# Which engine makes the low parts of the pair weights: all on VectorE instead of a share on GpSimd

## The chip, the cores and the metric

One NeuronCore of a Trainium2 chip. The metric is the device time of one execution in microseconds (us), the median of the runs. The profile is one further execution of the same kernel.

## The reference

512 samples each pick one row from each of 32 tables (64 wide, float32). For each of the 496 pairs of fields (i, j) a 64x64 matrix `w` gives one number, z = e_i · w · e_j. The z and 16 dense features go through three dense layers to one output per sample:

```
p = e[:, ids_x, :];  q = e[:, ids_y, :]
pw = einsum('bpi,pij->bpj', p, w)
z  = einsum('bpj,bpj->bp', pw, q)
h  = concatenate([z, dense_ctx], axis=1)
h  = relu(h @ W_top1 + b_top1);  h = relu(h @ W_top2 + b_top2)
y  = h @ W_top3
```

## The kernel before

The fields are taken in 16 pairs m = 0 to 15 (fields 2m and 2m+1). For each m GpSimd issues eight indirect DMAs (line 413), one for each of four tiles of 128 samples and each of the two fields; they read table rows into `gathered`, a ring of four m. TensorE then transposes the four tiles into one of four PSUM `slots` (line 607; the step "fields m"). ScalarE copies that slot to `e_pairs`, `pair_part` and `e_parts` (lines 441 to 446), VectorE subtracts what the shorter float32r form holds and leaves the low part in `pair_part` (line 510; the step "lows m"), and ScalarE puts that in the other halves of `e_parts` (lines 452, 454).

`w` arrives by SyncE's queue in `raw`. It is used in chunks of up to four rows i for one m (64 chunks; `chunks_of(m)` of them for each m). For each chunk ScalarE makes the high part `w_high` (line 465), and then one subtraction, `low_part` (line 346), makes `w_low = raw - w_high`, 128x512 elements (128x256 for a chunk of two rows). Both lie in rings of four chunks. This is the step "weights". The engine that runs the subtraction is chosen by `by_pool`: VectorE for m below `POOL_SPLITS_FROM`, GpSimd from there on. On GpSimd it stands in the same queue as the gathers, on VectorE in the same queue as the products. TensorE waits for it through a semaphore of its own for each engine.

A block (m, i), for i below 2m, is the work on two fields j with one i: TensorE multiplies the 128x128 weights, high and low part, with `e_parts` into a slot (line 631), VectorE multiplies the slot with `e_pairs` into `products`, a ring of eight (line 538), and TensorE sums each product over the partitions (line 581); it does so for up to four blocks together, which is a group of eight records in the profile, behind the fourth block after them. There are 240 blocks. A diagonal step for each m handles the pair inside m (lines 618, 529). TensorE needs a free slot before each fields, diagonal and block step. Behind all of it come the dense layers (lines 639, 643, 671).

All engines follow one list of steps, `STEPS = schedule()`. `schedule()` is a planner: it keeps three clocks (`pool`, `tensor`, `vector`) and decides where in the list each gather, each split of weights and each fields step goes. Its costs are constants: a gather costs 1 on the clock of GpSimd (written out in line 119), a subtraction there `POOL_SPLIT = 1.2`, a block 0.66, a diagonal 0.41, transposes 0.45, a step of VectorE 0.58, and a gather lands `LANDING = 2.5` after it. A fields step is placed when its gathers have landed by the planner's clocks, or when three blocks are left before it is needed. In the list it has a fixed place: TensorE, which works strictly in order, waits there (line 606) for the real gathers of that m. GpSimd waits before the first gather of an m until fields m-4 has been transposed (line 115).

Of the kernel before, what the change touches and what calls it, by code (L numbers as in the profile page):

```python
# [41 lines left out]
MS = FIELDS // 2  # L42
# [4 lines left out]
SLOTS = 4  # L47
PRODUCT_RING = 8
GATHER_RING = 4
POOL_SPLITS_FROM = 8  # L50
SUM_LAG = 4

POOL_SPLIT = 1.2
# [36 lines left out]
def schedule():  # L90
# [21 lines left out]
    def gather_until(limit):  # L112

        nonlocal pool, gathered
        while gathered < len(gathers) and gathers[gathered][0] < taken + GATHER_RING and pool < limit:
            steps.append(("gather", *gathers[gathered]))
            if gathers[gathered][0] >= GATHER_RING:
                pool = max(pool, taken_at[gathers[gathered][0] - GATHER_RING])
            pool += 1
            landed[gathers[gathered][0]] = pool + LANDING  # L120
            gathered += 1
# [7 lines left out]
    def split_chunk():  # L129
        nonlocal pool, split  # L130
        if split < len(chunks):
            if chunks[split][0] >= POOL_SPLITS_FROM:
                gather_until(tensor)
# [67 lines left out]
def dlrm_tower(nc, dense_ctx, ids, tables, W_top1, b_top1, W_top2, b_top2, W_top3, w, out):  # L201
# [22 lines left out]
    def by_pool(step):  # L224
        return step[0] == "weights" and chunks[step[1]][0] >= POOL_SPLITS_FROM

# [469 lines left out]
```

## Time and profile before

| | us |
|---|---|
| median of 3 runs | 288.74 |
| lowest and highest | 284.9, 289.76 |
| span of the profiled execution | 287.1 |
| TensorE busy | 241.4 |
| VectorE busy | 187.8 |
| GpSimd busy | 186.8 |
| ScalarE busy | 98.7 |

The span runs from the first to the last instruction of the profiled execution; it is 1.6 us below the median. In the rows, PE is TensorE, PEld its weight loads, DVE VectorE, ACT ScalarE, POOL GpSimd. What stands in brackets behind an instruction is the engine's idle time before it and what ended it. "issue" is time in which the engine waited for nothing that the profile shows. Issue of DMAs by GpSimd counts as busy here, with some 0.3 us between them.

### The profile page before, as it was taken

The page shows a single profiled execution, that of the slowest core. Times are in us where ns is not written, and L with a number is a line of the kernel's source. Part 1 is how long each engine was busy: PE and PEld are TensorE (multiplying, and loading weights), DVE is VectorE, ACT ScalarE, POOL GpSimd, SP SyncE. Part 2 cuts the span into 40 slices and gives each one's busy share as a digit, 9 for nine tenths or more (in the row PEclk, how much of TensorE's full clock was granted, in tenths as well). Part 3 has the DMA queues.
Part 4 walks back from the last instruction along what each step waited for, and adds up shares of the span by engine and source line. Part 5 has one row for each costly group of instructions (what it writes and reads, how often), then busy time and mean ns, then how long its engine had stood idle before and what let it go on. Part 6 is the DMA issues. An engine that isn't in the chain of part 4 may idle for free.

```text
span 287.1 us, 3671 instructions
## 1 busy us (share of the span) xinstructions
PE 241.4 (84%) x1160; PEld 122.4 (43%) x1160; DVE 187.8 (65%) x305; ACT 98.7 (34%) x175; POOL 186.8 (65%) x181
## 2 busy tenths in 40 slices
PE   5221447597698599999999999999999999999995
PEld 2010324244344354555455445544554555553441
DVE  1131243587799668898788787989888788783021
ACT  2063155155256244416253261633415112200011
POOL 4777777777777788797987969898973533400000
PEclk9999999889999989999999999999999999999999
DMA  4574273127625662277534675200062000000000
GB/s 60 114 154 111 46 170 73 29 53 167 140 62 135 144 150 53 49 162 164 124 65 106 149 165 131 49 20 18 18 170 54 10 2 0 0 2 0 0 0 0
DMA packets 47298, 22.37 MB, mean 78 GB/s; under 512 B 42412, under 2 KB 42928, under 8 KB 47280
## 3 DMA queue, kind: packets, MB, share of 16 engines
q1 hardware_dynamic: 41584, 17.91, 27.5%
q0 software_dynamic: 4096, 4.20, 8.1%
q10 hardware_dynamic: 1600, 0.04, 0.3%
q8 instruction: 9, 0.15, 0.2%
q14 instruction: 9, 0.07, 0.1%
HBM read 14.78 MB, written 0.00 MB: 51 GB/s over the span
## 4 chain that ended last, share of the span: by engine, by line
PE 53%; POOL 30%; issue 9%; DMA 4%; ACT 3%; DVE 1%
PE slots L631 28%; POOL gathered L413 27%; PE z_ps L581 15%; PE slots L639 5%; DMA gathered<-in_tbl,ids_sb 4%; POOL w_low L346 3%; PE z_ps L643 2%; PE slots L607 1%; PE slots L618 1%; DMA ids_sb<-in_ids 1%; ACT w_high L465 0%; ACT e_parts L454 0%; ACT e_parts L452 0%; ACT e_pairs L441 0%; ACT pair_part L442 0%
## 5 line engine op out<-in xcount | busy, mean ns | idle before, releaser
L538 DVE TENSOR_TENSOR products<-slots,e_pairs 128x512 f32<-128x512 f32 x240 | 152.3, 683 | 43.1 <-PE slots L631 41.0
L413 POOL DMA_INDIRECT gathered<-in_tbl,ids_sb x128 | 126.4, 987 | 35.1 <-issue 32.6
L631 PE MATMUL slots<-e_parts,w_high 128*128 128x512 f32 x240 | 103.7, 432 | 0.1
L631 PE MATMUL slots<-e_parts,w_low 128*128 128x512 f32 x240 | 96.2, 401 | 0.0
L346 POOL TENSOR_TENSOR w_low<-raw,w_high 128x512 fp32r<-128x512 f32 (+1 forms) x48 | 59.9, 1250 | 27.5 <-ACT w_high L465 26.9
L631 PEld LDWEIGHTS slots<-e_parts,w_high 128*128 128x128 f32 x240 | 46.8, 195 | 56.0 <-issue 35.2
L465 ACT ACTIVATE w_high<-raw 128x512 fp32r<-128x512 f32 (+1 forms) x64 | 38.1, 603 | 93.0 <-PE slots L631 85.2
L581 PE MATMUL z_ps<-products,selector 128*32 128x512 f32 x480 | 69.7, 620 | 0.0
L631 PEld LDWEIGHTS slots<-e_parts,w_low 128*128 128x128 f32 x240 | 46.5, 194 | 7.5
L607 PE MATMUL slots<-identity,gathered 128*128 128x128 f32 x64 | 16.3, 330 | 28.4 <-DMA gathered<-in_tbl,ids_sb 28.4
L441 ACT ACTIVATE e_pairs<-slots 128x512 f32<-128x512 f32 x16 | 9.6, 598 | 55.3 <-PE slots L607 55.3
L607 PEld LDWEIGHTS slots<-identity,gathered 128*128 128x128 f32 x64 | 9.3, 155 | 37.3 <-DMA gathered<-in_tbl,ids_sb 33.9
L581 PEld LDWEIGHTS z_ps<-products,selector 128*32 128x32 f32 x480 | 10.2, 109 | 24.2 <-issue 17.4
L529 DVE TENSOR_TENSOR d_products<-slots,e_pairs 64x512 f32<-64x512 f32 x16 | 11.1, 694 | 12.7 <-PE slots L618 12.4
L618 PE MATMUL slots<-e_parts,d_high 128*128 128x512 f32 x16 | 8.4, 526 | 10.6 <-ACT e_parts L454 10.6
L510 DVE TENSOR_TENSOR pair_part<-e_pairs,pair_part 128x512 fp32r<-128x512 f32 x16 | 11.5, 721 | 6.0 <-ACT pair_part L442 6.0
L346 DVE TENSOR_TENSOR w_low<-raw,w_high 128x512 fp32r<-128x512 f32 (+1 forms) x16 | 9.8, 617 | 8.0 <-ACT w_high L465 8.0
L639 PE MATMUL slots<-raw 128*128 128x512 f32 x32 | 14.2, 595 | 0.0
L618 PEld LDWEIGHTS slots<-e_parts,d_high 128*128 128x128 f32 x16 | 3.3, 206 | 18.6 <-ACT e_parts L454 14.1
L546 DVE TENSOR_SCALAR raw<-slots,b_sb 128x512 f32<-128x512 f32 x2 | 1.5, 751 | 14.1 <-PE slots L639 14.1
L452 ACT ACTIVATE e_parts<-pair_part 64x512 fp32r<-64x512 f32 x16 | 10.0, 622 | 1.5 <-DVE pair_part L510 1.3
L454 ACT ACTIVATE e_parts<-pair_part 64x512 fp32r<-64x512 f32 x15 | 9.4, 630 | 0.2
(35 smaller groups left out, 86.4 us busy)
## 6 DMA issues: line engine op xcount, KB each, us to landing
raw<-in_L_rec_w SPq DMA_DIRECT2D x112, 64.0 KB, 2.5
raw<-raw SPq DMA_DIRECT2D x28, 256.0 KB, 3.0
gathered<-in_tbl,ids_sb POOLq DMA_INDIRECT x128, 2.6
raw<-in_L_rec_w SPq DMA_DIRECT2D x16, 48.0 KB
raw<-in_L_rec_w SPq DMA_DIRECT2D x16, 32.0 KB
raw<-in_W_top SPq DMA_DIRECT2D x1, 512.0 KB
raw<-in_L_rec_w SPq DMA_DIRECT2D x16, 16.0 KB
raw<-in_W_top SPq DMA_DIRECT2D x16, 2.0 KB
```

Source lines behind the costliest of these rows:

```text
L346: return engine.tensor_tensor(low, src, high, ALU.subtract)
L413: pool.indirect_dma_start(out=gathered[:, m % GATHER_RING, t, f, :], out_offset=None, in_=tables[2 * m + f], in_offset=bass.IndirectOffset ...
L452: last = nc.scalar.activation(e_parts[64:128, 2 * m, :], pair_part[0:64, :], ACT.Copy)
L465: nc.scalar.activation(w_high[:, c % SPLIT_RING, 0:rows, :].rearrange("p i (j l) -> p i j l", j=2), src, ACT.Copy).then_inc(w_high_ready, 1)
L510: nc.vector.tensor_tensor(pair_part[:], e_pairs[:, m, :], pair_part[:].bitcast(F32), ALU.subtract).then_inc(pair_split, 1)
L529: nc.vector.tensor_tensor(d_products[half:half + 64, m // 2 % 2, :], slots[64:128, n % SLOTS, :], e_pairs[64:128, m, :], ALU.mult).then_in ...
L538: nc.vector.tensor_tensor(products[:, q % PRODUCT_RING, :], slots[:, n % SLOTS, :], e_pairs[:, m, :], ALU.mult).then_inc(products_ready, 1)
L581: return nc.tensor.matmul(z_ps[32 * quadrant:32 * quadrant + 32, t, :], selector[:, 31 - r:63 - r], of, start=False, stop=last, skip_group ...
L607: last = nc.tensor.transpose(slots[:, n % SLOTS, P * t:P * t + P], gathered[:, m % GATHER_RING, t, :, :].rearrange("p f k -> p (f k)"), id ...
L618: last = nc.tensor.matmul(slots[:, n % SLOTS, :], weights[:, m // 2 % 2, m % 2, :, :].rearrange("p c l -> p (c l)"), e_parts[:, 2 * m, :], ...
L631: last = nc.tensor.matmul(slots[:, n % SLOTS, :], weights[:, c % SPLIT_RING, i % 4, :], e_parts[:, i, :], start=part == 0, stop=part == 1)
L639: return nc.tensor.matmul(slots[:, (FILLS + n) % SLOTS, :], w1_sb[:, k, P * n:P * n + P], z_sb[:, k, :], start=k == 0, stop=k == 3, skip_g ...
```

## The change

One constant. `MS` is 16, so no chunk has m of 16 or more: `by_pool` is never true, and all 64 subtractions run on VectorE. Before, the 48 chunks of m = 8 to 15 had theirs on GpSimd, 16 ran on VectorE.

```
--- before.py
+++ after.py
@@ -47,7 +47,7 @@
 SLOTS = 4
 PRODUCT_RING = 8
 GATHER_RING = 4
-POOL_SPLITS_FROM = 8
+POOL_SPLITS_FROM = MS
 SUM_LAG = 4
 
 POOL_SPLIT = 1.2
```

The same constant is read in the planner, `split_chunk()` (line 132): a subtraction on GpSimd advances the planner's clock of GpSimd, one on VectorE that of VectorE. So the list of steps changes too. With either constant the planner's rules give these places, as the number of blocks that stand ahead of a fields step in the list:

| fields | 8 | 9 | 10 | 11 | 12 | 13 | 14 | 15 |
|---|---|---|---|---|---|---|---|---|
| before | 44 | 58 | 78 | 100 | 120 | 142 | 162 | 182 |
| after | 44 | 54 | 63 | 73 | 83 | 92 | 102 | 112 |

Up to chunk 15 (the last of m = 7) both lists are the same. The order of the blocks and of the chunks among themselves is unchanged throughout: a chunk is split behind every fourth block, three chunks ahead. Behind fields 15, in its new place, 128 blocks and 30 splits (chunks 34 to 63) are left; between fields 8 and fields 15 there are 18 (chunks 16 to 33).

## Rows read from the trace of the kernel before

**Rows 1.** Page, part 1: busy us, share of the span, instructions of each engine.

```profile
PE 241.4 (84%) x1160; PEld 122.4 (43%) x1160; DVE 187.8 (65%) x305; ACT 98.7 (34%) x175; POOL 186.8 (65%) x181
```

**Rows 2.** Page, part 4: the chain that ended last, shares by line.

```profile
PE slots L631 28%; POOL gathered L413 27%; PE z_ps L581 15%; PE slots L639 5%; DMA gathered<-in_tbl,ids_sb 4%; POOL w_low L346 3%; PE z_ps L643 2%; PE slots L607 1%; PE slots L618 1%; DMA ids_sb<-in_ids 1%; ACT w_high L465 0%; ACT e_parts L454 0%; ACT e_parts L452 0%; ACT e_pairs L441 0%; ACT pair_part L442 0%
```

**Rows 3.** Windows by stage: window, length, busy us per engine (count), clock, DMA, GB/s.

```profile
0.00:98.65 98.65, 56.98 (x245) 29.11 (x246) 49.85 (x87) 38.54 (x70) 73.63 (x79) 0.98 0.49 103
98.65:164.05 65.40, 64.48 (x332) 33.68 (x333) 53.65 (x86) 26.04 (x46) 54.59 (x52) 0.97 0.53 112
164.05:260.70 96.65, 96.52 (x506) 50.28 (x507) 81.05 (x128) 31.22 (x54) 58.54 (x52) 1.00 0.22 50
```

**Rows 4.** Timeline, TensorE: start, us, transposes (fields 8, 10, 12), idle before.

```profile
98.65 0.33 PE L607 MATMUL slots<-identity,gathered 128*128 128x128 f32 x1 [3.03 <-DMA gathered<-in_tbl,ids_sb]
...
128.85 0.33 PE L607 MATMUL slots<-identity,gathered 128*128 128x128 f32 x1 [0.23 <-DMA gathered<-in_tbl,ids_sb]
...
164.05 0.33 PE L607 MATMUL slots<-identity,gathered 128*128 128x128 f32 x1 [0.69 <-DMA gathered<-in_tbl,ids_sb]
```

**Rows 5.** Windows for line 413 alone: gathers in a stretch, granted clock.

```profile
64.75:95.19 30.44, 23.43 (x23) 1.00 0.57 124
95.19:103.20 8.01, 6.18 (x6) 0.79 0.75 164
```

**Rows 6.** Timeline, GpSimd: gathers.

```profile
87.21 1.43 POOL L413 DMA_INDIRECT gathered<-in_tbl,ids_sb  x1 [0.31 <-issue]
...
91.46 0.94 POOL L413 DMA_INDIRECT gathered<-in_tbl,ids_sb  x1 [0.30 <-issue]
...
95.20 0.95 POOL L413 DMA_INDIRECT gathered<-in_tbl,ids_sb  x1 [0.30 <-issue]
...
103.22 0.95 POOL L413 DMA_INDIRECT gathered<-in_tbl,ids_sb  x1 [0.30 <-issue]
...
125.58 0.95 POOL L413 DMA_INDIRECT gathered<-in_tbl,ids_sb  x1 [0.30 <-issue]
```

**Rows 7.** Timeline, VectorE: subtractions and products.

```profile
87.15 0.68 DVE L346 TENSOR_TENSOR w_low<-raw,w_high 128x512 fp32r<-128x512 f32 x1
...
91.79 0.69 DVE L346 TENSOR_TENSOR w_low<-raw,w_high 128x512 fp32r<-128x512 f32 x1 [0.20 <-ACT w_high L465]
92.40 0.68 DVE L538 TENSOR_TENSOR products<-slots,e_pairs 128x512 f32<-128x512 f32 x1
...
226.50 2.48 DVE L538 TENSOR_TENSOR products<-slots,e_pairs 128x512 f32<-128x512 f32 x4 [0.55 <-PE slots L631]
```

**Rows 8.** Windows on VectorE for line 346, then line 510, alone.

```profile
64.75:95.19 30.44, 4.52 (x7) 1.00 0.57 124
...
64.75:95.19 30.44, 2.12 (x3) 1.00 0.57 124
```

**Rows 9.** Timeline, TensorE: groups of eight sums (line 581).

```profile
99.84 1.94 PE L581 MATMUL z_ps<-products,selector 128*32 128x512 f32 x8
...
179.96 1.07 PE L581 MATMUL z_ps<-products,selector 128*32 128x512 f32 x8
...
189.51 1.06 PE L581 MATMUL z_ps<-products,selector 128*32 128x512 f32 x8
...
192.55 1.07 PE L581 MATMUL z_ps<-products,selector 128*32 128x512 f32 x8
...
196.05 1.06 PE L581 MATMUL z_ps<-products,selector 128*32 128x512 f32 x8
...
216.46 1.07 PE L581 MATMUL z_ps<-products,selector 128*32 128x512 f32 x8
```

**Rows 10.** Lines by form: the subtraction on GpSimd, busy us, mean ns, idle before.

```profile
L346 POOL TENSOR_TENSOR w_low<-raw,w_high 128x512 fp32r<-128x512 f32 x44 | 56.9, 1296 | 25.9 <-ACT w_high L465 25.4
```

**Rows 11.** Waits: who waited for whom, us, times, longest.

```profile
PEld slots L631 <- issue: 35.2, 40, 1.7
...
PEld slots L631 <- POOL w_low L346: 6.7, 8, 0.8
```

More of the change, by code:

```diff
@@ L49 @@
 GATHER_RING = 4
-POOL_SPLITS_FROM = 8
+POOL_SPLITS_FROM = MS
 SUM_LAG = 4
```

## Prediction, made before the change was run

> **What bounds the kernel now.** I read these views in this order: the page's busy shares, the chain that ended last, the windows by stage, then the timelines of TensorE, GpSimd and VectorE around the transposes and the windows for single lines, and last the waits, for what could be won. "Fields m" is the step that transposes the m-th pair of gathered fields; TensorE runs it in its place in the order, and waits there for all eight gathers of m.
>
> TensorE is busy 84% of the span, VectorE and GpSimd 65% each [rows 1]. In the chain TensorE's blocks have 28%, its sums 15%, and GpSimd's gathers 27% [rows 2]. So there are two regimes, and the question is where one ends. The windows answer: up to 98.65 us TensorE is busy 57.0 of 98.7 us, from 98.65 to 164.05 it is busy 64.5 of 65.4, and from there to 260.7 it is busy 96.5 of 96.7 [rows 3]. 98.65 is the moment when fields 8 finds its last gather; TensorE had waited 3.03 us for it. After that the waits for gathers are small, 0.23 us at fields 10 and 0.69 us at fields 12 [rows 4], and there is less than 1 us of idle time in which others could hide. The reader is to see that the stage in which GpSimd also does subtractions is a stage in which TensorE is not starved.
>
> **The order of work moves; this is the large part.** The changed constant also goes through the planner. It charges a gather 1.0 us and a subtraction on GpSimd 1.2 us. Without the latter it believes that the gathers are finished much earlier, and places the transposes earlier among the blocks: fields 9 to 15 stand behind 54, 63, 73, 83, 92, 102 and 112 blocks, where before they stood behind 58, 78, 100, 120, 142, 162 and 182. Everything up to fields 8 is unchanged.
>
> Real gathers don't come one per 1.0 us. Undisturbed, they start 1.25 us apart (91.46 to 95.20 is three) [rows 6]. A stretch of 23 took 30.44 us, and six more 8.01 [rows 5]. The excess has a cause that the timelines show: a gather that starts just behind a VectorE subtraction takes longer. The gather at 87.21 took 1.43 us where 0.95 is usual, behind a subtraction begun at 87.15 that took 0.68 [rows 6, 7]. In the stretch of 23 gathers VectorE ran 7 subtractions of w and 3 of the fields: 30.44 - 23 x 1.25 = 1.69 us of excess over 10 subtractions, 0.17 us each [rows 5, 8].
>
> Here a page is weighed. The Trainium skill, "SBUF — State Buffer", section "SBUF: two separate sides", says that a VectorE operation with two SBUF inputs holds the shared ports only against a GpSimd operation that reads SBUF. If a gather counted as one that only writes, the excess would be nothing and the sum below 4.1 us smaller; the gather of 1.43 us speaks against that [rows 6].
>
> *When the last gather lands.* Gather number 77 (from 0) starts at 103.22 in both kernels, as the next step on GpSimd is the first subtraction. Number 127 comes 50 later [rows 6]: 50 x 1.25 = 62.5, so 165.7 undisturbed. In this stretch VectorE will run 18 subtractions of w (numbers 16 to 33) and 6 of the fields (9 to 14). At 0.17 us each that is 4.1 us: 169.8. The bounds are nothing (165.7) and 0.5 us each, the row of 1.43 us, 12 us (177.7). From the start of the last gather to its transpose it took 3.45 us at fields 8 (95.20 to 98.65) and 3.27 at fields 10 (125.58 to 128.85) [rows 4, 6]. I take 3.3: the wait of fields 15 ends at about **173.1** (169.0 to 181).
>
> *Is TensorE really waiting at that time?* Four blocks with their sums take 3.04 us (189.51 to 192.55), 0.76 a block; with a diagonal they take 3.50 (192.55 to 196.05), so it adds 0.46 [rows 9]. Between fields 9 and 10 there will be 9 blocks and one diagonal: 6.8 + 0.5, and about 0.7 for the transposes, 8.0 us; the next stretches hold 10, 10, 9, 10 and 10 blocks, some with a diagonal, 8.0 to 8.8 us. Eight gathers take 10.0 us undisturbed, 10.6 at the pace above. Fields 9 is a near tie: TensorE gets there 10 blocks after fields 8, 98.65 + 7.6 and what the transposes and a lower clock (below) take, some 108 us; its last gather, number 79, starts 2.5 us after 103.22 and is there at 109.0. Behind it each stretch leaves TensorE idle for some 2 us, 6 x 2.1 = 12.6 in all. The early transposes win nothing: each field is used much later, so the queue waits for data that no block behind it needs yet.
>
> **What is left after fields 15.** In the kernel before, the transposes of fields 12 end their wait at 164.05 with 120 blocks issued; the span ends at 287.1, 123.05 us later. In the changed kernel fields 15 takes that place with 112 issued. So add 8 blocks, 8 x 0.76 = 6.1 us. Take off fields 13, 14 and 15, which no longer come: from the sums at 179.96 to those at 216.46 are 11 intervals of four blocks, 33.4 us by the pace above, and two diagonals, 0.9; the stretch is 36.5 long, so the three fields steps in it cost 2.2 us together [rows 9]. In round numbers, 123.05 + 6.1 - 2.1 = **127.05 us** is left (the windows' 96.65 us and the 26.4 of the dense layers behind it are its base [rows 3]).
>
> **The subtractions themselves.** 48 leave GpSimd, 44 of them 1.30 us long, and come to VectorE at 0.69 [rows 7, 10]. On VectorE starts are closer than durations: a subtraction at 91.79 and the next product at 92.40, 0.61 apart; four products take 2.48 us, so (2.48 - 0.69)/3 = 0.60 [rows 7]. Every four blocks VectorE idles 0.55 us, waiting for TensorE [rows 7]; 4 x 0.60 + 0.60 = 3.00 against TensorE's 3.04. So the cover is nearly used up but holds. Over the rest behind fields 15: 128 products (76.8 us), 30 subtractions (18.0), 4 diagonals (0.7 each), 0.9 for the fields' and the diagonals' low parts, 98.6 us; TensorE has 127.05 - 26.4 = 100.65 up to the dense layers. The last 13 blocks have no subtraction, and without them it is 90.8 against 90.8. With no slack over the whole, some waits will show. Bounds: nothing, and 18 us if no subtraction found cover. I take 0.7, close to the lower one, as the four-block rows have room. Nothing else queues behind them: their input comes from ScalarE, which is 34% busy [rows 1].
>
> **The clock.** After the 3.03 us wait at fields 8 the granted clock was 0.79 over 8 us, the lower of TensorE's two levels (1.2 GHz) in part of it: eight sums took 1.94 us instead of 1.06 [rows 4, 5, 9]. Between fields 9 and 15 this lies in the idle 2 us. Behind fields 15 it counts: nothing to 1.8 us (0.9 for one group of sums, and as much for the blocks around it); I take 0.8, since after the wait of 0.69 us the clock stayed at 1.00 [rows 3, 4] and 2 us lie between.
>
> **Sum.** 173.1 + 127.05 + 0.7 + 0.8 = 301.6 us of span, against 287.1: **+14.5**. What GpSimd no longer does frees nothing on this path. The profiled span is 1.6 us below the median of 288.74, so 303.2; I say **303**.
>
> **Rivals.**
> *A gather is held more.* The subtractions could fall into step with the gathers, each costing it the worst row's 0.5 us: 12 us instead of 4.1, and 303 becomes 311. For it: in that stretch both engines would follow the same gathers, so the meetings needn't be random. Against: 10 subtractions averaged 0.17. Chance 0.08.
> *VectorE becomes the bound behind fields 15.* It decides once five operations take more than 3.04 us; if nothing is covered, 17 us more, 320; with a third of it, 309. For: 90.8 against 90.8. Against: 0.60 a step in the rows. Chance 0.09.
> *No change.* If fields were transposed early without a wait, the time would stay 288 to 290. That needs eight gathers in 8.8 us, 1.1 each, or a planner whose order were the old one. No row has gathers closer than 1.25. At their undisturbed pace, landing in 3.27 us and with nothing for VectorE and the clock, the sum is still 169.0 + 127.05 + 1.6 = 297.6. Chance 0.06.
> *Faster.* The old kernel's waits are then what counts: TensorE's weight loads waited 6.7 us, 8 times, for GpSimd's subtraction, and it lost 0.9 to gathers [rows 4, 11]. Without them, 287.1 - 7.6 = 279.5, or 281 beside the median. It decides if transposes stayed behind their gathers. Against: each of the 8 is 0.8 us, and the 35.2 us put down to issue, 40 times, are gaps of the same size (0.9) with nothing to wait for, so they stay [rows 11]. The Trainium skill, "GPSIMD Engine Reference", section "4.1 Engine selection", sends elementwise work to VectorE since GpSimd is about twice as slow; our rows agree (1.30 against 0.69 us), and by that rule alone this would be the outcome. Chance 0.03.
>
> **How the numbers follow.** The forecast has 0.74. Its own range is 297 to 309, from the gathers' pace and landing (169 to 177) and up to 3 us for VectorE and the clock. Taking in part of the two slower rivals, 8 in 10 lie in 297 to 311. 2% is what a measurement here can tell, 5.8 us: slower means above 294.5. Slower: 0.74 + 0.08 + 0.09 = 0.91; same 0.06; faster 0.03.
>
> **What would show it.** Right: gathers back to back on GpSimd without a subtraction, the last starting near 170; TensorE waiting about 2 us for gathers at each of fields 10 to 15, 12 to 13 us more than before from 98.65 on; the chain's share of gathers well above 27%, up to about 173 us; then 127 to 129 us to the end. Wrong: no waits at those transposes; the last gather beyond 175; five VectorE operations in over 3.04 us with TensorE waiting for products; GpSimd's old 6.7 us showing as time won.

## The result: 303.0 us beside 287.4 us

The changed kernel takes 302.98 us in the median (302.47 to 303.59, 4 runs), the kernel before 287.44 (284.9 to 289.76, 4 runs). The ratio is 1.059, with a 95% interval of 1.052 to 1.067. Ratios and their intervals leave out runs that lie more than 1.5% above the fastest of their kernel (here the 289.76), medians are of all runs, and so a ratio is not quite the quotient of the medians. The profiled execution has a span of 300.6 us against 287.1.

The page, part 1 (busy us, share, instructions) and the chain's shares by line, of the changed kernel; they answer to [rows 1] and [rows 2]:

```profile
PE 245.3 (82%) x1160; PEld 121.2 (40%) x1160; DVE 211.8 (70%) x353; ACT 98.5 (33%) x175; POOL 129.5 (43%) x133
...
POOL gathered L413 33%; PE slots L631 26%; PE z_ps L581 14%; PE slots L639 5%; DMA gathered<-in_tbl,ids_sb 4%; PE z_ps L643 2%; PE slots L618 1%; DMA ids_sb<-in_ids 1%; PE slots L607 0%; POOLq L232 0%; DVE e_pairs L549 0%; DVE products L538 0%; ACT w_high L465 0%; ACT e_parts L454 0%; ACT e_parts L452 0%
```

The work is the same; GpSimd has lost 48 instructions and VectorE gained 48, and VectorE is still only 70% busy. What grew in the chain is the gathers, from 27% of a shorter span to 33%.

The windows cut where fields 8 and fields 15 end their waits (window, length, then busy us and instructions of PE, PEld, DVE, ACT, POOL, clock, DMA share, GB/s). They answer to [rows 3]:

```profile
0.00:97.03 97.03, 58.57 (x246) 30.13 (x247) 49.15 (x87) 38.62 (x70) 72.17 (x79) 0.96 0.48 101
97.03:173.45 76.42, 62.52 (x313) 29.52 (x314) 60.07 (x98) 34.52 (x62) 57.34 (x55) 1.00 0.47 104
173.45:274.20 100.75, 100.75 (x526) 52.23 (x527) 99.28 (x166) 22.37 (x38) 0.00 (x0) 1.00 0.19 46
```

Up to 97.03 both kernels run the same list of steps. That fields 8 ends its wait 1.6 us sooner is not the change's doing: in the profiled executions with the same list up to there it ends between 95.2 and 98.7 us. This is called the luck of the early gathers below. In the middle stretch TensorE is idle for 76.42 - 62.52 = 13.9 us; in the kernel before it lost 0.9 us in the 65.4 us behind fields 8. Behind 173.45 it is busy to the dense layers. The transposes show where it stands (timeline of TensorE, fields 8, 9, 11, 12, 15), beside [rows 4]:

```profile
97.03 0.33 PE L607 MATMUL slots<-identity,gathered 128*128 128x128 f32 x1 [1.57 <-DMA gathered<-in_tbl,ids_sb]
...
107.64 0.33 PE L607 MATMUL slots<-identity,gathered 128*128 128x128 f32 x1 [1.49 <-DMA gathered<-in_tbl,ids_sb]
...
130.17 0.33 PE L607 MATMUL slots<-identity,gathered 128*128 128x128 f32 x1 [1.71 <-DMA gathered<-in_tbl,ids_sb]
...
140.31 0.33 PE L607 MATMUL slots<-identity,gathered 128*128 128x128 f32 x1 [2.48 <-DMA gathered<-in_tbl,ids_sb]
...
173.45 0.33 PE L607 MATMUL slots<-identity,gathered 128*128 128x128 f32 x1 [0.94 <-DMA gathered<-in_tbl,ids_sb]
```

Who waited for whom between 97 and 173.5 us in the changed kernel:

```profile
PE slots L607 <- DMA gathered<-in_tbl,ids_sb: 11.0, 7, 2.5
...
DVE w_low L346 <- ACT w_high L465: 8.2, 6, 2.2
...
PE slots L631 <- DVE products L538: 2.7, 4, 0.9
...
PE slots L631 <- ACT e_parts L446: 1.8, 2, 1.0
```

Of the 11.0 us for gathers 1.6 belong to fields 8, at the window's edge; 9.4 are new. The rest of the 13.9 are waits for a free slot: 2.7 us until VectorE has made its product of the slot, and 1.8 until ScalarE has made its last copy of the slot of a fields step. The second row, VectorE waiting for ScalarE at its subtractions, stood in no part of the prediction; the experiments come back to it.

### The profile page after: what moved, and what is told of

Its sections match the earlier page's. It is cut to its first block, busy times and chain, and to the rows that moved or that the text cites. A ratio compares the mean times of both kernels' runs of the same rounds, so it can differ in the third digit from the quotient of the medians.

```text
span 300.6 us, 3671 instructions
## 1 busy us (share of the span) xinstructions
PE 245.3 (82%) x1160; PEld 121.2 (40%) x1160; DVE 211.8 (70%) x353; ACT 98.5 (33%) x175; POOL 129.5 (43%) x133
## 4 chain that ended last, share of the span: by engine, by line
PE 48%; POOL 33%; issue 11%; DMA 4%; ACT 1%; DVE 0%; POOLq 0%; DVEq 0%; ACTq 0%
POOL gathered L413 33%; PE slots L631 26%; PE z_ps L581 14%; PE slots L639 5%; DMA gathered<-in_tbl,ids_sb 4%; PE z_ps L643 2%; PE slots L618 1%; DMA ids_sb<-in_ids 1%; PE slots L607 0%; POOLq L232 0%; DVE e_pairs L549 0%; DVE products L538 0%; ACT w_high L465 0%; ACT e_parts L454 0%; ACT e_parts L452 0%
## 5 line engine op out<-in xcount | busy, mean ns | idle before, releaser
L413 POOL DMA_INDIRECT gathered<-in_tbl,ids_sb x128 | 129.0, 1008 | 39.8 <-issue 38.1
L631 PE MATMUL slots<-e_parts,w_high 128*128 128x512 f32 x240 | 105.3, 439 | 4.5 <-DVE products L538 2.7
L346 DVE TENSOR_TENSOR w_low<-raw,w_high 128x512 fp32r<-128x512 f32 (+1 forms) x64 | 41.6, 651 | 16.0 <-ACT w_high L465 16.0
L442 ACT ACTIVATE pair_part<-slots 128x512 fp32r<-128x512 f32 x16 | 9.5, 592 | 0.0
```

Source lines behind the costliest of these rows:

```text
L346: return engine.tensor_tensor(low, src, high, ALU.subtract)
L413: pool.indirect_dma_start(out=gathered[:, m % GATHER_RING, t, f, :], out_offset=None, in_=tables[2 * m + f], in_offset=bass.IndirectOffset ...
L631: last = nc.tensor.matmul(slots[:, n % SLOTS, :], weights[:, c % SPLIT_RING, i % 4, :], e_parts[:, i, :], start=part == 0, stop=part == 1)
```

## The experiments

In the comparisons the kernel before had medians of 285.95 to 288.97 us in the different groups of runs, single runs from 284.25 to 290.35; so ratios are given where they decide, and the stretch from the diagonal of m = 8 to that of m = 15 in the profiles, in which the luck of the early gathers has no part. Each stretch is that of one execution.

### The order and the engine apart

The planner is told the old thing while all subtractions run on VectorE (the lines that change):

```
+PLANNED_FROM = 8
-            if chunks[split][0] >= POOL_SPLITS_FROM:
+            if chunks[split][0] >= PLANNED_FROM:
```

> All subtractions on VectorE as in the changed kernel, but the planner is still told that those of m = 8 and up run on GpSimd, so the list of steps is that of before: fields 9 to 15 stand behind 58, 78, 100, 120, 142, 162 and 182 blocks. If the order is the cause: the gathers still run without a break and end near 170 us, TensorE waits less than 2 us for gathers behind fields 8, and the time is that of before, 286 to 290 us. If it is the load on VectorE (subtractions in place of idle time, gathers held): TensorE waits for VectorE instead and the time stays at 297 us or more.

Measured: 294.14 us (292.84 to 294.65, 4 runs), ratio 1.025 [1.017, 1.032]. It hit neither forecast. The order accounts for 302.98 - 294.14 = 8.8 us of the loss, and 7.4 us stay with the old order (294.14 beside 286.73 for the kernel before in the same group of runs). TensorE has no wait for gathers behind fields 8, as the order theory says, but it is slower from block to block.

The converse, with `POOL_SPLITS_FROM = 8` for the engines and `PLANNED_FROM = MS` for the planner:

> The converse: the subtractions of m = 8 and up stay on GpSimd as in the kernel before, the list of steps is that of the changed kernel. If the order is the cause: worse than either. The last gather comes after 50 intervals of 1.25 us and 18 subtractions at 1.2 us each behind 103 us, near 187 us, fields 15 ends at 190 and 127 us follow: 317 us and more, up to 325 where GpSimd also waits for ScalarE. If VectorE's load is the cause: the time of before, 288 us.

Measured: 322.51 us (one run alone, so without an interval), span 320.6. The last gather starts at 187.92 and fields 15 ends its wait at 190.91, 1 us from the forecast. So with the early places the time is set by the gathers, and whatever stands between them on GpSimd is paid in full. Given this order, taking the subtractions off GpSimd is worth some 20 us; given the old one, it costs 7.

### What the order theory missed

> The old order of steps with no work for GpSimd but the gathers, as in the run with the old order (294.1 us), and each subtraction of w replaced by a memset on VectorE; the low parts of w are left out. The run with the old order lost 5.9 us between the diagonals of m = 8 and m = 15, in the groups of four blocks with a fields step or a diagonal among them. If what is lost there is VectorE's time: it goes, 285 to 288 us. If it is something in how TensorE waits for VectorE's semaphore, or in the order: 292 to 294 us.

Beside the planner's lines above:

```
-            return engine.tensor_tensor(low, src, high, ALU.subtract)
+            return engine.memset(low.bitcast(F32), 0.0)
```

Measured: 286.92 us (286.56 to 289.69, 10 runs), ratio 1.001 [0.997, 1.005]. By the total this looks like the first theory, VectorE's time. The stretch says less: diagonal 8 to diagonal 15 took 235.76 - 104.94 = 130.8 us here, 134.2 in the run with the old order and 128.3 before. A memset of 128x512 takes 0.49 us in the mean, against 0.69 for the subtraction, so VectorE still has work in each one's place. The run gave 3.3 us of the 5.9 back, and the rest came from an early part that was 4 us quicker. The run doesn't separate VectorE's time from a wait that it can absorb.

> The old order, and of the subtractions of m = 8 and up the even chunks on VectorE and the odd ones on GpSimd. VectorE then has 3.0 + 2.4 us of work in 6.08 us, 0.34 us of room per group of four blocks beside the 0.6 us that a fields step costs it. If the loss is VectorE's lack of room: nearly all of it goes, 286 to 288 us, not half. If each subtraction costs by itself: half of the 7.4 us stays, 290 us. If a GpSimd with less work before the gathers helps: below 286 us.

Again with the planner's lines above:

```
-        return step[0] == "weights" and chunks[step[1]][0] >= POOL_SPLITS_FROM
+        return step[0] == "weights" and chunks[step[1]][0] >= PLANNED_FROM and step[1] % 2 == 1
```

Measured: 289.1 us (286.35 to 289.75, 10 runs), ratio 1.007 [1.002, 1.012]; the stretch took 128.8 us. Half the subtractions cost 0.5 us of the 5.9 there, so the loss isn't proportional to their number; the total lies between the two forecasts, 286 to 288 and 290, and settles neither.

The waits of VectorE's queue name a candidate. Between 108 and 245 us in the run with the old order, the only row:

```profile
DVE w_low L347 <- ACT w_high L466: 6.1, 7, 1.4
```

The kernel before has no such row on VectorE, for there GpSimd took these waits. VectorE waited for TensorE instead, and of that the run with the old order has nothing. The kernel before, between the same times:

```profile
DVE products L538 <- PE slots L631: 17.6, 34, 1.0
```

One of the seven waits for ScalarE, in the timelines of ScalarE and then of VectorE of that run (line numbers are one higher than before):

```profile
148.58 0.60 ACT L442 ACTIVATE e_pairs<-slots 128x512 f32<-128x512 f32 x1 [1.86 <-PE slots L608]
...
151.77 0.63 ACT L455 ACTIVATE e_parts<-pair_part 64x512 fp32r<-64x512 f32 x1
152.43 1.15 ACT L466 ACTIVATE w_high<-raw 128x512 fp32r<-128x512 f32 x2
```

```profile
151.02 1.27 DVE L539 TENSOR_TENSOR products<-slots,e_pairs 128x512 f32<-128x512 f32 x2
153.09 0.69 DVE L347 TENSOR_TENSOR w_low<-raw,w_high 128x512 fp32r<-128x512 f32 x1 [0.80 <-ACT w_high L466]
153.70 2.48 DVE L539 TENSOR_TENSOR products<-slots,e_pairs 128x512 f32<-128x512 f32 x4
```

A fields step and its lows step put six copies on ScalarE (148.58 to 152.4), and the high part of the next chunk comes after them. VectorE comes to the subtraction first, waits 0.80 us, and the next products wait behind it, though TensorE doesn't need that chunk before it has gone through those that were split ahead. So VectorE's queue was changed alone: it runs a subtraction of m = 8 and up two products later, or earlier where the next split would overtake it (the planner's lines and an assertion are left out here):

```
-            for s in STEPS:
+            order, held = [], None
+            for s in STEPS:
+                if s[0] in ("weights", "diagonals") and held:
+                    order.append(held[0])
+                    held = None
+                if s[0] == "weights" and chunks[s[1]][0] >= 8:
+                    held = [s, 2]
+                    continue
+                order.append(s)
+                if s[0] == "block" and held:
+                    held[1] -= 1
+                    if held[1] == 0:
+                        order.append(held[0])
+                        held = None
+            for s in order:
```

> The old order with all subtractions on VectorE (294.1 us), but VectorE runs each subtraction of m = 8 and up two products later in its own queue. In that run VectorE waited 6.1 us, 7 times, at a subtraction for ScalarE's high part, which stands behind the four copies of a fields step; in the kernel before GpSimd took such waits. If these waits at the head of VectorE's queue are the loss: they go, and the time is 287 to 289 us, about that of before. If it is the 0.6 us a subtraction by itself: the same work is done, 293 to 294 us.

Measured: 285.37 us (283.69 to 288.88, 10 runs), ratio 0.994 [0.990, 0.999]. The same 64 subtractions, 8.8 us less than with the old order alone. Of these the stretch between the diagonals explains 6.1; in the profiles the rest lies ahead of it, where diagonal 8 starts at 104.47 instead of 108.92, as in the run with memsets (104.94); as the lists are the same up to there, that part is the luck of the early gathers. The windows from diagonal 8 to diagonal 15 (columns as above), one fence each for the kernel before, the old order, and the old order with later subtractions:

```profile
109.53:237.81 128.28, 127.23 (x672) 66.02 (x670) 108.89 (x173) 48.18 (x84) 98.36 (x90) 1.00 0.37 82
```

```profile
108.92:243.08 134.16, 132.71 (x671) 62.97 (x669) 127.60 (x213) 48.06 (x84) 47.36 (x46) 1.00 0.36 79
```

```profile
104.47:232.51 128.04, 127.63 (x671) 65.50 (x669) 127.25 (x213) 48.06 (x84) 49.54 (x48) 1.00 0.37 86
```

VectorE's busy time is that of the run with the old order, 127 us, in a stretch of 128.0: it is busy nearly all the time, and the stretch is no longer than before. The row of its waits for ScalarE in this stretch:

```profile
DVE w_low L347 <- ACT w_high L466: 0.2, 1, 0.2
```

Some 6 us of waits at the head of the queue are gone, and 6.1 us of the stretch with them. But a wait there doesn't cost its length by itself. The runs with memsets and with half the subtractions have such waits too; their rows between 108 and 245 us, and the windows from diagonal to diagonal, the memsets first:

```profile
DVE w_low L347 <- ACT w_high L466: 7.0, 7, 1.5
...
104.94:235.76 130.82, 130.64 (x672) 63.72 (x670) 121.17 (x214) 48.19 (x84) 45.16 (x47) 1.00 0.38 83
```

```profile
DVE w_low L347 <- ACT w_high L466: 3.2, 4, 1.4
...
109.50:238.28 128.78, 128.09 (x671) 65.12 (x669) 119.01 (x193) 48.09 (x84) 71.46 (x68) 1.00 0.38 83
```

With memsets 7.0 us of waits lengthen the stretch by 2.5 us (130.8 against 128.3), with half the subtractions 3.2 us by 0.5. So the loss is wait and work together. In the run with the old order VectorE is busy for 127.6 us and waits at subtractions for 6.1, which is 133.7 of the 134.2 us, and it never waits for TensorE: there it is the bound. Take away the waits, and its 127 us just fit into the 128 that TensorE needs; leave the waits and lighten the work, and it makes up for most of them.

### The same cure in the new order

> The changed kernel with its own order, but VectorE runs each subtraction of m = 8 and up two products later in its queue. In the changed kernel VectorE also waited for ScalarE's high part there, 7.7 us, 6 times, between 108 and 245 us. If the early fields steps tie that stretch to the gathers, these waits lie in TensorE's idle time and taking them away wins next to nothing: 301 to 303 us, fields 15 still near 173 us. If they add to it as they did in the old order (294.1 against 285.4 us): 295 to 299 us.

Measured: 301.49 us (301.14 to 303.6, 4 runs), against 302.98 without. VectorE's wait for ScalarE between 108 and 245 us fell from 7.7 to 1.0 us, and yet fields 15 ends its wait at 172.55 instead of 173.45: TensorE gets there earlier and waits 2.29 us for the last gather instead of 0.94. The four together:

| median us (ratio to the kernel before) | subtraction in its old place on VectorE | two products later |
|---|---|---|
| new order | 302.98 (1.059) | 301.49 (1.049) |
| old order | 294.14 (1.025) | 285.37 (0.994) |

One cause hides in the other. By the medians the wait at the head of the queue costs 8.8 us in the old order and 1.5 in the new; the new order costs 8.8 us or 16.1. By the ratios the wait costs 3.0% and 1.0%, the order 3.5% and 5.5%, with intervals of up to 1.2% either way on each ratio; that the wait costs anything in the new order is not shown. The old order's 285.37 may hold some luck of the early gathers, as said above, so 6 us is the safer figure for the wait there.

### The terms of the sum

> The changed kernel and its order, but every subtraction of w is replaced by a memset of the same tile on VectorE, which reads nothing; so this kernel leaves out the low parts of w. It prices the gathers that are held. In the changed kernel 50 gathers behind 101.8 us took 67.6 us, 5.1 more than at 1.25 us each, with 18 subtractions of w and 6 of the fields among them, 0.21 us each. If these hold the gathers: about 1 to 1.5 us of excess is left, fields 15 ends near 169.5 us, and the time is 298 to 300 us. If the gathers are slowed by something else: the excess stays and the time is 302 to 303 us.

The edit is the memset above, in the changed kernel. Measured: 296.28 us (295.27 to 297.65, 4 runs). The windows of line 413 over 50 gathers, of the changed kernel and of this one:

```profile
101.79:169.38 67.59, 52.35 (x50) 1.00 0.43 95
```

```profile
100.37:163.10 62.73, 47.50 (x50) 1.00 0.49 102
```

62.73 us for 50 gathers is 1.25 us each; the excess of 5.1 us is gone but for 0.2. The timelines of the changed kernel show what a gather meets, VectorE's instruction first and then the gathers that start while it runs:

```profile
101.40 0.69 DVE L346 TENSOR_TENSOR w_low<-raw,w_high 128x512 fp32r<-128x512 f32 x1 [0.67 <-ACT w_high L465]
101.80 1.12 POOL L413 DMA_INDIRECT gathered<-in_tbl,ids_sb  x1 [0.30 <-issue]
...
156.43 2.48 DVE L538 TENSOR_TENSOR products<-slots,e_pairs 128x512 f32<-128x512 f32 x4
157.63 0.94 POOL L413 DMA_INDIRECT gathered<-in_tbl,ids_sb  x1 [0.31 <-issue]
158.82 0.68 DVE L346 TENSOR_TENSOR w_low<-raw,w_high 128x512 fp32r<-128x512 f32 x1
158.88 1.44 POOL L413 DMA_INDIRECT gathered<-in_tbl,ids_sb  x1 [0.30 <-issue]
...
169.33 0.68 DVE L346 TENSOR_TENSOR w_low<-raw,w_high 128x512 fp32r<-128x512 f32 x1
169.39 1.44 POOL L413 DMA_INDIRECT gathered<-in_tbl,ids_sb  x1 [0.30 <-issue]
```

and of the run with memsets:

```profile
160.57 0.48 DVE L346 MEMSET w_low<- 128x512 f32 x1 [2.32 <-ACT w_high L465]
160.62 0.94 POOL L413 DMA_INDIRECT gathered<-in_tbl,ids_sb  x1 [0.30 <-issue]
```

Between 97 and 174 us of the changed kernel 20 of the 54 gathers start while a subtraction runs, of w or of the fields. 18 of them take 0.97 to 1.46 us and end some 0.82 us behind the subtraction; the other two start with under 0.05 us of it left. None of the 34 others takes more than 0.95, though 23 start during a product. A subtraction reads two tiles of SBUF, a product one of SBUF and one of PSUM, a memset none. So what slows a gather here is a VectorE instruction with two SBUF inputs, for as long as it still runs, and not VectorE being busy. The time fell further than forecast (296 against 298 to 300): the early gathers also came sooner, the first of the 50 by 1.4 us, and TensorE found all gathers of fields 15 there at 166.0.

> The changed kernel with a second, equal subtraction on VectorE beside each of the 64, into a spare tile. If VectorE's cover is used up by the one (3.00 us of VectorE in TensorE's 3.04 for four blocks): behind fields 15 each four blocks take 3.60 us instead of 3.04, 30 x 0.55 = 16 us, and the 18 before it hold gathers for 3.8 us: some 320 us in all. If there is cover left: 303 to 308 us.

The two lines that matter; the spare tile, its semaphore and a wait for it are left out:

```
+                    nc.vector.tensor_tensor(extra, src, high, ALU.subtract).then_inc(spare_done, 1)
                     low_part(nc.vector, c).then_inc(w_low_vector, 1)
```

(`extra` is the spare tile.) Measured: 324.59 us (one run). Groups of sums on TensorE behind fields 15:

```profile
227.02 1.06 PE L590 MATMUL z_ps<-products,selector 128*32 128x512 f32 x8
...
230.61 1.06 PE L590 MATMUL z_ps<-products,selector 128*32 128x512 f32 x8
...
234.21 1.07 PE L590 MATMUL z_ps<-products,selector 128*32 128x512 f32 x8
```

3.60 us for four blocks, as worked out from six VectorE operations of 0.60. The cover is one subtraction per four blocks and no more. The total is 4.6 us above the 320 that was expected; the transposes of fields 15 start at 178.0 us with no wait for a gather, so in this run VectorE holds TensorE back ahead of them too.

### Other costs in the planner

> The changed kernel with a planner that charges a gather 1.31 us (1.0 before) and a landing of 3.3 us (2.5 before), as measured. Fields 8 to 15 then stand behind 51, 63, 76, 90, 102, 115, 129 and 141 blocks. If the order is the cause: the waits behind fields 8 go, and most of the 3 us at fields 8 and of the waits at fields 6 and 7 with them: 283 to 287 us, faster than before by 1 to 4 us. If VectorE's load is the cause: 297 us or more.

> The kernel before (subtractions of m = 8 and up on GpSimd) with the same planner costs, 1.31 us a gather and 3.3 us of landing. Fields 8 to 15 stand behind 51, 69, 86, 107, 126, 153, 172 and 201 blocks. Only the early waits can be won here: 284 to 288 us. Beside the run with all subtractions on VectorE and the same planner costs it gives the price of the move itself, with an order that fits in both: the order theory expects less than 2 us either way, the theory of VectorE's load at least 8 us in favour of this one.

The planner's lines, in both runs:

```
+GATHER = 1.31
-            pool += 1
+            pool += GATHER
-LANDING = 2.5
+LANDING = 3.3
```

Measured: 293.22 us (ratio 1.022 [1.015, 1.029]) with all subtractions on VectorE, 289.51 (1.009 [1.006, 1.012]) with those of m = 8 and up on GpSimd. Both miss. In the first TensorE's waits for gathers behind fields 8 are gone, which is worth the step from 302.98 us to about the time of the old order (294.14) and no more, for VectorE still waits at its subtractions for ScalarE (8.9 us, 6 times, from 105 to 220 us). Whether later subtractions would win it back here was not run. In the second, fields 9, 11 and 13 stand three blocks ahead of their diagonals, and TensorE waits there for the last of ScalarE's copies (3.0 us in 3 waits; the kernel before has none in the same stretch). The measured cost of a gather isn't enough to place a step well: the planner charges nothing for the six copies and the subtraction between a fields step and its diagonal. The two runs lie 3.7 us apart, which is again neither the less than 2 us of the one theory nor the 8 or more of the other.

> The kernel before, engines unchanged, but the planner may not place fields 8 ahead of the ninth block of m = 7; it then stands behind 51 blocks instead of 44, fields 9 to 15 behind 57, 77, 99, 119, 141, 161 and 181. If an early place of a fields step costs what TensorE waits there, the 3.03 us of fields 8 go and nothing comes for it: 283 to 285 us beside 286.7 to 288.7 for the kernel before. If the waits of single fields steps are made up elsewhere: no difference.

```
-                    or gathered >= 8 * (taken + 1) and tensor >= landed[taken]):
+                    or gathered >= 8 * (taken + 1) and tensor >= landed[taken]
+                    and (taken != 8 or i >= 8)):
```

Measured: 290.55 us, ratio 1.018 [1.009, 1.027]; slower, where a gain was expected. Two waits of TensorE, at diagonal 8 and at fields 9:

```profile
105.14 0.50 PE L619 MATMUL slots<-e_parts,d_high 128*128 128x512 f32 x1 [0.88 <-ACT e_parts L455]
...
110.42 0.48 PE L608 MATMUL slots<-identity,gathered 128*128 128x128 f32 x1 [3.76 <-DMA gathered<-in_tbl,ids_sb]
```

Diagonal 8 comes 4.4 us sooner than at 109.53 before, and fields 9, which stands right behind it in the list, waits 3.76 us for its gathers. The wait moved on by one step. The gathers' own time is the bound up to there, and moving this one step wins nothing.

> Both together: all subtractions on VectorE, two products later in its queue, the old order with fields 8 behind 51 blocks. If order and waits at the head of the queue are all that the change costs, GpSimd's subtractions were not needed at all: 283 to 286 us, as fast as the kernel before with fields 8 later, or faster than the kernel before. If VectorE's load costs by itself: 289 us or more.

Measured: 287.97 us (285.0 to 289.03, 10 runs), ratio 1.004 [0.999, 1.010]. The same happens: 2.6 us slower by the median than without fields 8 moved. The best version is the one without it: all subtractions on VectorE, the old order, each subtraction two products later. It is as fast as the kernel before. The ratio of 0.994 rests on six of its ten runs, at 283.7 to 285.4 us; the other four took 288.2 to 288.9, and over all runs the two means are 286.1 and 286.7 us, 0.2% apart. That it is faster is not shown.

## Why the prediction was right, and where it wasn't

*The order moves and the gathers set the time of fields 15.* Right, and shown from both sides: the new order with the subtractions on GpSimd ends fields 15 at 190.9, and with memsets, which hold no gather, it is 6.7 us faster. The forecast was 173.1, the trace has 173.45. Its terms were less exact than that, and their errors met: gather 77 starts at 101.80 instead of 103.22 (-1.4), the 24 subtractions cost 0.21 us each instead of 0.17 (+1.0), and the last gather took 4.06 us from its start at 169.39 to the transpose instead of 3.3 (+0.8), of which 0.5 is that a subtraction held this gather too (1.44 us instead of 0.94).

*TensorE idle for 2.1 us at each of fields 10 to 15, 12.6 in all.* The total was 13.9, the parts were not as put: 9.4 us are waits for gathers, fields 9 had 1.5 of them and fields 10 none, and 4.5 us were waits for free slots. As the stretch is tied to the gathers, it doesn't matter for the time who holds TensorE in it.

*127.05 us behind fields 15.* 300.6 - 173.45 = 127.15.

*0.7 us for VectorE and 0.8 for the clock.* Neither is seen: together with the 127.05 they were to make 128.6. Four blocks take 3.04 us there too, with one interval 0.25 longer behind the diagonal of m = 13, and the granted clock is 1.00 over that stretch; the wait ahead of it was 0.94 us. The balance of 3.00 against 3.04 held, and doubling the subtraction showed that it is an edge.

*The total of 303.* It is closer to 302.98 than its parts: the span was put at 301.6 and is 300.6, and the median lies 2.4 us above the profiled span, not 1.6. These two errors met as well, by luck.

*"Nothing else queues behind them: their input comes from ScalarE, which is 34% busy."* This step failed. A mean share says nothing of the six copies that a fields and a lows step put on ScalarE. A subtraction is a wait at the head of VectorE's queue, and products stand behind it. In this change all but 0.15 us of these waits lie ahead of fields 15, where TensorE is held by the gathers anyway, and they cost 1.5 us by the medians if anything; in the old order they cost 6 to 8.8. So the sentence that the order is the large part holds for the sum that was asked and not for the change as such: undoing the order alone brings back 8.8 of the 15.5 us.

*The rivals.* "VectorE becomes the bound" was priced behind fields 15, where it doesn't happen; with the old order it is real, as work and waits together. "A gather is held more" was 0.04 us a subtraction in size: the worst row's 0.5 us came for some gathers, and others met only the end of a subtraction or none. "Faster" fell as argued: TensorE's 6.7 us behind GpSimd's subtractions [rows 11] were the usual gaps behind a group of sums. In the run with the old order gaps of the same 0.8 us are there between 108 and 245 us, put down to VectorE's subtraction 20 times (16.8 us) and to issue 17 times (12.9 us).

*Whether a subtraction holds a gather at all.* By the Trainium skill, "SBUF — State Buffer", section "SBUF: two separate sides", a VectorE operation with two SBUF inputs and a GpSimd operation that reads SBUF shut each other out for a whole instruction, whichever starts first. The trace agrees, with the issue of a gather behaving like an operation that reads: gathers start 1.35 us apart with such subtractions among them and 1.25 with memsets, and a held one ends some 0.82 us behind the subtraction.

## What to carry to other kernels

A constant that names an engine may also be an input of the order: before pricing the move of an instruction, work out which steps change their place, and read each moved wait against the real pace of what it waits for. When work is moved into another in-order queue, price the wait that comes with it, what stands behind it and the slack that is left to make up for it, not only its duration; a placement two instructions later can be worth more than the choice of engine. And a wait taken from one step of a chain that is bound by gathers comes back at the next.

## What the runs showed that was not expected

VectorE can be 99% busy for 128 us (127.25 of 128.04) and the stretch is no longer than in the kernel before, where it was busy for 108.9 of 128.3, as long as nothing in its queue waits. And a cost of 6 us, hidden under another bound, was hardly to be seen in the total of the changed kernel: only the old order brought it out.
